# ScalarE in place of VectorE scales the third and fourth query tile's probabilities by the inverse sums

### What does this kernel compute?

```python
h = _layernorm(x) * (1 + ca) + sa
q_latent, kv_latent = h @ wq_down, h @ wkv_down          # 192 and 128 wide
q = concat(q_latent @ wq_up, rope(q_latent @ wq_rope))   # 16 heads, 128 + 64
k = concat(kv_latent @ wk_up, rope(h @ wk_rope))
scores = einsum('bqhd,bkhd->bhqk', q, k) / sqrt(192)
attn = softmax(where(causal_mask, -inf, scores))
x = x + ga * (einsum('bhqk,bkhd->bqhd', attn, kv_latent @ wv_up).reshape(b, l, 2048) @ wo)
x = x + gb * moe(_layernorm(x) * (1 + cb) + sb)          # 16 experts, 4 per token, and a shared one
```

### Which lines change?

ScalarE gets a `normalize` of its own. It scales tiles 2 and 3 (the third and fourth) in place, after both exponentials and ahead of `context_high`; the two calls on VectorE go. Tiles 0 and 1 stay on VectorE.

```diff
@@ ScalarE
+            def normalize(b, k, par, i):
+                act.wait_ge(rsum_ready, at_head(b, k) * TT + (i + 1))
+                nc.scalar.activation(probs[:, par, i, 0:(i + 1) * P], probs[:, par, i, 0:(i + 1) * P], ACT.Copy,
+                                     scale=rsum[:, par, i:i + 1]).then_inc(probs_ready, 1)
+
@@ ScalarE, step with the output projection
                     query_high(b, k + 1, new)
                     exps(b, k, cur, 3)
+                    normalize(b, k, cur, 2)
+                    normalize(b, k, cur, 3)
                     context_high(b, k, j)
                     return
@@ VectorE, step with the output projection
                     query_low(b, k + 1, new)
-                    normalize(b, k, cur, 2)
                     invert(b, k, cur, 3)
                     context_low(b, k, j)
-                    normalize(b, k, cur, 3)
                     return
```

### Where does the old version spend its time?

One profiled execution on the slowest core, in us unless ns is written; L12 is line 12 of the kernel. 1 busy time (PEld: TensorE's weight loads), 2 busy tenths in 40 slices (PEclk: granted clock), 3 DMA queues, 4 the chain that ended last, 5 costly groups with the idle time before them and its releaser, 6 DMA issues. The chain is left out here.

```text
span 2028.8 us, 32333 instructions
## 1 busy us (share of the span) xinstructions
PE 1853.2 (91%) x9892; PEld 1596.2 (79%) x9893; DVE 1083.7 (53%) x2752; ACT 635.7 (31%) x1475; POOL 921.9 (45%) x882
## 2 busy tenths in 40 slices
PE   5879999899989999899958999999799999999991
PEld 4368887788778887788847888888699999999990
DVE  2647786777857787677746654444422222222224
ACT  0224443444434444444421111111223333323330
POOL 0333344643555335643421155532555455656755
PEclk9989999999999999999979999999899999999996
DMA  9521120333112230322145033321453444345987
GB/s 293 194 97 40 58 104 16 127 84 111 51 63 84 73 138 17 109 73 85 70 145 214 32 132 139 142 85 19 153 181 121 166 169 162 126 164 190 217 181 179
DMA packets 113437, 243.72 MB, mean 120 GB/s; under 512 B 23081, under 2 KB 41385, under 8 KB 110142
## 3 DMA queue, kind: packets, MB, share of 16 engines
q1 hardware_dynamic: 85768, 158.35, 23.3%
q0 software_dynamic: 18880, 74.72, 12.8%
q10 hardware_dynamic: 8698, 9.51, 1.7%
HBM read 177.24 MB, written 86.93 MB: 130 GB/s over the span
## 5 line engine op out<-in xcount | busy, mean ns | idle before, releaser
L65 PE MATMUL ps_routed<-wt_hi,h_tile_hi 128*128 x632 | 211.8, 335 | 6.0 <-DVE h_tile_lo L2208 6.0
L67 PE MATMUL ps_routed<-wt_hi,h_tile_lo 128*128 x632 | 205.1, 325 | 0.0
L66 PE MATMUL ps_routed<-wt_lo,h_tile_hi 128*128 x632 | 204.6, 324 | 0.0
L697 POOL TENSOR_TENSOR qr_lo<-qr_full,qr_hi 128x512 fp32r<-128x512 f32 x64 | 83.0, 1297 | 248.7 <-DVE qr_hi L1214 248.7
L822 ACT ACTIVATE pt_hi<-ps_attn 128x128 fp32r<-128x128 f32 (+3 forms) x256 | 110.2, 436 | 249.8 <-PE ps_attn L1001 247.8
L828 ACT ACTIVATE probs<-ps_attn,nmx 128x128 f32<-128x128 f32 (+3 forms) x256 | 134.7, 527 | 131.7 <-DVE nmx L1233 130.8
L703 POOL TENSOR_TENSOR xt<-xt,gated 128x512 f32<-128x512 f32 x64 | 82.2, 1289 | 198.7 <-DVE gated L1362 198.7
L2215 DVE SCALAR_TENSOR_TENSOR act<-ps_routed,slot_weight,silu 128x352 f32<-128x352 f32 x79 | 46.1, 584 | 216.7 <-PE ps_routed L67 216.7
L2079 POOL TENSOR_TENSOR wt_lo<-raw,wt_hi 128x704 fp32r<-128x704 f32 (+1 forms) x105 | 156.6, 1519 | 0.0
L65 PE MATMUL ps_shared<-h_hi,gu_hi 128*128 128x512 f32 x352 | 138.7, 394 | 13.2 <-DMA h_lo<-scratch_h_lo 13.2
L1203 DVE TENSOR_TENSOR pt_lo<-ps_attn,pt_hi 128x128 fp32r<-128x128 f32 (+3 forms) x256 | 122.6, 484 | 51.7 <-ACT pt_hi L822 51.0
(11 more groups left out here) (303 smaller groups left out, 5155.7 us busy)
## 6 DMA issues: line engine op xcount, KB each, us to landing
raw<-in_w_exp POOLq DMA_DIRECT2D x14, 2176.0 KB, 9.3
head_w_in<-scratch_head_w SPq DMA_DIRECT2D x64, 384.0 KB, 3.1
scratch_xs<-in_blank SPq DMA_DIRECT2D x16, 1320.0 KB, 6.6
rows_in<-scratch_xs SPq DMA_DIRECT2D x80, 256.0 KB, 2.7
scratch_xs<-y SPq DMA_DIRECT2D x79, 256.0 KB, 2.0
wmod<-in_wmod ACTq DMA_DIRECT2D x6, 1024.0 KB, 8.9
scratch_head_w<-head_w SPq DMA_DIRECT2D x16, 384.0 KB, 2.8
raw<-in_w_sgu SPq DMA_DIRECT2D x5, 1024.0 KB, 5.4
```

Of the source, the lines that this page charges most:

```text
L65: nc.tensor.matmul(out, w_hi, x_hi, start=start, stop=False)
L66: nc.tensor.matmul(out, w_hi, x_lo, start=False, stop=False)
L67: return nc.tensor.matmul(out, w_lo, x_hi, start=False, stop=stop)
L697: nc.gpsimd.tensor_tensor(qr_lo[:, par, :], qr_full[:, :], r32(qr_hi[:, par, :]), ALU.subtract).then_inc(qr_lo_ready, 1)
```

### What were the times without the change?

| what | before |
|---|---|
| median of 3 runs | 2029.93 us |
| the profiled execution's own time | 2030.63 us |
| its span | 2028.8 us |
| mean granted TensorE clock | 0.969 |
| TensorE matmul busy | 1853.2 us (91%) |
| VectorE busy | 1083.7 us (53%) |
| ScalarE busy | 635.7 us (31%) |
| GpSimd busy | 921.9 us (45%) |
| scaling on VectorE (L1242) | 256 instructions, 134.2 us, mean 524 ns |

### What was expected?

The prediction took TensorE to be the limit in attention, with the head-to-head loop through ctx_hi and ctx_lo deciding the change. Its sum was 2029.9 + 5 (18 late steps) - 1 (relief elsewhere) = 2034 us, range 2026 to 2043 us.

### What happened to the run time?

Change in run time: +0.62%.

| what | before | after |
|---|---|---|
| median (4 runs each, run side by side) | 2029.91 us (2026.85 to 2034.49) | 2044.36 us (2040.32 to 2045.86) |
| ratio after / before | | 1.0062, 95% interval 1.0045 to 1.0079 |
| profiled execution: time, span | 2030.63, 2028.8 us | 2045.86, 2044.0 us |
| VectorE busy / ScalarE busy | 1083.7 / 635.7 us | 1020.1 / 706.8 us |
| attention, 140 us to 1035 (1049) us: TensorE busy | 846.39 of 895 us | 859.65 of 909 us |

Slower by 0.6%. The changed kernel timed once more gave 1.0042 (1.0028 to 1.0056). By these two ratios the loss is 8.5 and 12.6 us, by the medians 10.1 and 14.5 us; the span of the profiled execution above is 15.2 us longer. The scalings moved as meant: 63.6 us left VectorE and 71.1 us came to ScalarE.

What follows compares the result with a forecast made beforehand.

Steps and rivals of the forecast that it cites:

- TensorE is the limit, and the scalings that leave VectorE are worth nothing by their busy time, at most 1 us elsewhere: Attention: TensorE busy 166.60 of 180 us, so moving 128 scalings off VectorE gives back at most 1 us elsewhere.
- In a plain step the transposes start about 0.2 us late: Plain step: ctx_hi runs 677.3 to 677.9, ctx_lo to 678.6, so the second tile's transposes start about 0.2 us late.
- 18 such steps at 0.3 us, 5 us: Steps where GpSimd's splits of wo slow the second tile's scaling ahead of qc_lo: 18 x 0.3 = 5 us lost.
- The 0.4 us put for a step with a later qc_lo: Steps where qc_lo comes later still, as at a group's end: transposes could start 0.4 us late.
- The steps without GpSimd's splits of wo end ctx_lo just in time: Steps in which GpSimd does no splits of wo: ctx_lo still ends just in time, no loss counted.
- other TensorE work stands ahead of the wait where rows are turned or a group is projected: Steps with row transposes and the output projection: 1 to 3 us of other TensorE work precedes the wait.
- In the tail the 1.42 us scaling goes away and ScalarE's longer queue takes the same time, no change: Tails: the 1.42 us scaling holding ctx_lo back goes, ScalarE's longer queue takes the same time; no change.
- The rival, that ScalarE's scalings fit the slack and it ends near 2024 us: Plain steps' 0.79 us slack holds, freed VectorE serves maxima and tails earlier: near 2024 us; faster by over 0.3% given 0.10.

### Why was the prediction right in direction and main mechanism, and short in size?

The main cause is where ctx_hi stands in ScalarE's queue. The change puts two scalings ahead of ctx_hi, ScalarE's copy of a head's context, and ctx_lo and the next head's transposes of the second tile wait for that copy. With ctx_hi put ahead of the scalings, and the same work on the same engine, the kernel took 2027.85 us, 0.9982 of before, against 1.0062 and 1.0042 for the changed kernel in two sets of runs. (A plain step is that of a head with neither an output projection nor turned rows; qc_lo is the low part of the next head's query, which VectorE writes just ahead; a tail is the last step of a batch.) The forecast was 2034 us, 4 us slower than before, in a range of 2026 to 2043 us. The first median, 2044.36 us, lies just above that range; the second, 2040.58 us, and the first ratio applied to 2029.9 us, 2042.5 us, lie within it. A loss of over 0.3% had been given a chance of 0.37, less than the 0.53 for a change within 0.3%, and the range held because it was wide: of the 13.0 us that the traces put into single steps, 4.8 us are in the plain steps that the sum had, 2.0 us in the output projections and 6.4 us in the tails' clock, which it did not have, and the tails' waits cancel (1.2 us less in three, 1.2 us more in the fourth).

*TensorE is the limit, and the scalings that leave VectorE are worth nothing by their busy time, at most 1 us elsewhere.* Nearly right: with ctx_hi first, which leaves only the relief, the kernel gained 0.2%, 3.8 us by the medians.

*In a plain step the transposes start about 0.2 us late.* Right: TensorE waited 0.24 to 0.26 us for ctx_lo there, and the step went from 9.52 to 9.78 us. Counted from the end of qc_lo, ctx_hi started at 0.73 us (forecast 0.63) and ctx_lo ended at 2.03 us (forecast 1.93). The 0.1 us is the fourth tile's scaling: it took 0.73 us and held the queue for 0.63 us, where 0.5 us was put; over all heads such a scaling took 0.72 us and the third tile's 0.61 us. The Trainium skill's page "ScalarE: Activation LUTs", under "What ACT_TABLE_LOAD costs", gives about 280 ns plus 0.833 ns for each element of a row where one operand is a pointer, and about 93 ns of overlap between neighbours; that is an estimate of 600 and 706 ns, and the trace agrees within 3% (medians of 607 and 723 ns). By it the start of ctx_hi would have been forecast 0.1 us later.

*18 such steps at 0.3 us, 5 us.* Right: the 18 were all longer, by 0.24 to 0.29 us, 4.8 us in sum (4.7 us in the second trace). A nineteenth was missed, two steps ahead of the fourth batch's tail, 0.27 us. With ctx_hi first in the plain steps alone the 18 were 1.0 us shorter than before. The 0.4 us put for a step with a later qc_lo, as at the end of a batch, did not come: in the first three batches that step was 0.1 to 0.4 us shorter than before. In the trace of before TensorE's own scores wait for qc_lo there (1.24 us in the third batch), so that the transposes come later with it.

*The steps without GpSimd's splits of wo end ctx_lo just in time, and other TensorE work stands ahead of the wait where rows are turned or a group is projected.* Right where rows are turned (those steps were at most 0.03 us longer); missed at the output projection, by a term of 2 us. The projection needs ctx_lo and starts right behind the scores of the second tile. Before:

```profile
697.22 0.28 PE L67 MATMUL ps_attn<-kr_hi,qr_lo 128*128 128x256 f32 x1
697.34 0.40 PE L1029 MATMUL ps_attn<-wo_hi,ctx_hi 128*128 128x512 f32 x1
697.58 0.40 PE L1030 MATMUL ps_attn<-wo_lo,ctx_hi 128*128 128x512 f32 x1
```

In the changed kernel:

```profile
705.91 0.69 DVE L1212 TENSOR_TENSOR ctx_lo<-ps_attn,ctx_hi 128x512 fp32r<-128x512 f32 x1 [1.27 <-ACT ctx_hi L842]
...
706.52 0.28 PE L67 MATMUL ps_attn<-kr_hi,qr_lo 128*128 128x256 f32 x1
...
706.73 0.49 PE L1038 MATMUL ps_attn<-wo_hi,ctx_hi 128*128 128x512 f32 x1
...
707.06 0.39 PE L1039 MATMUL ps_attn<-wo_lo,ctx_hi 128*128 128x512 f32 x1
```

At the even pace of 0.12 us the projection would start at 706.64. ctx_lo ends at 706.60, and in the plain step the transposes started 0.15 us behind its end; here the start is 706.73, 0.09 us late, and the second matmul follows after 0.33 us and not 0.24 us, another 0.09 us. That is 0.18 us lost, and the list of waits names none of it. Eleven of the twelve such places were 0.13 to 0.22 us longer, and the twelve together 1.95 us. "Just in time" was read to a tenth of a microsecond, the accuracy of an estimate that was itself off by 0.1 us.

*In the tail the 1.42 us scaling goes away and ScalarE's longer queue takes the same time, no change.* This step failed, in two ways. For the waits it held in three batches of four: with the change in the step ahead of the tail alone, those three tails were 0.4 us shorter than before, because GpSimd's last split of wo came sooner (TensorE's wait for it fell from 1.0 to 0.6 us). The fourth batch's tail was 1.1 us longer: no GpSimd work runs there, the scaling on VectorE took 0.42 us and not 1.42 us, and one batch's row had been carried to all. More was lost to what the forecast didn't have at all, the clock.

*Not priced: the granted clock in the tails.* In the changed kernel all four tails fell to 0.50 of full speed, 1.2 GHz, for about 3 us, right behind two waits of 1.74 and 0.59 us in the third; the trace of before holds waits of 1.72 and 1.01 us there and stays at full clock. Comparing the changed kernel with the one that has ctx_hi first in the plain steps alone (2030.28 us, 0.9995), where the tails keep their waits and run at full clock, the four tails are 6.4 us apart in the traces and the plain steps 5.8 us. So a swap in the plain steps took back all that the change cost, half of it in tails whose own code it left alone. That the fall needs the late plain steps isn't so: with only the third tile moved, TensorE waited for ctx_lo in no plain step, the plain steps were 0.5 us shorter in sum than before, and two tails fell; and with ctx_hi ahead of both scalings everywhere one tail fell. It isn't the length of the tail's own waits either, nor the step ahead of it. The traces point to where the waits lie in time: within a trace all changes of the granted clock lie on one even grid of instants, and in 11 of the 14 tails that fell TensorE was idle for longer between two neighbouring instants than in any of the 18 that did not; the other three overlap with these. In the two traces of the changed kernel the falls came at the same place of each tail, to within 0.25 us. What sets the grid against a kernel's tails stays open, and no experiment moved it. The Trainium skill's page "TensorE: Matmul & The Clock Gate", under "What's actually happening", says that the chip watches activity in a window which runs on freely, whatever the kernel does, so that the point where the clock changes depends on where the work happens to lie in it. By that rule a shift of a few tenths of a microsecond, gathered over earlier steps, can move equal waits from a harmless place to a costly one; the traces agree in that equal waits had unequal clocks, and in the even grid of the changes.

*The rival, that ScalarE's scalings fit the slack and it ends near 2024 us,* was wrong for both tiles and right for one: with the third tile alone on ScalarE the kernel took 2029.73 us (0.9992, 0.9982 to 1.0002) and the plain steps lost nothing. ctx_hi then neither waits for the fourth tile's inverse nor stands behind a second scaling.

### What carries over to other kernels?

Before work is moved to an idle engine, look at what it will stand in front of in that engine's queue: here 31% busy said that ScalarE had room, and the chain behind the new work (ctx_hi, ctx_lo, transposes) had 0.79 us of slack. The same move behind ctx_hi was free, and slightly faster than before. Where a step is said to end "just in time", count it as late by the error of the estimate, and read one row for each place that a statement covers, since the batch without GpSimd work behaved unlike the other three.

### What did the runs show of the hardware?

- Equal waits of TensorE (1.74 and 0.59 us; 1.73 and 0.59 us) were followed by half clock in one kernel and by full clock in another; so were 1.71 and 1.02 us in one kernel and 1.72 and 1.01 us in another. What went with the fall was where the waits lay against the even grid on which each trace's clock changes lie (11 of 14 falls parted cleanly from 18 tails without). A fall cost 1.6 us a tail, as much as six late plain steps.
- VectorE's scaling of a 128x256 tile took 0.35 us alone and 0.78 to 1.39 us where a subtraction or addition of 128x512 tiles on GpSimd ran for most of it; beside GpSimd's 128x512 copy alone it took 0.35 to 0.59 us. GpSimd's split of wo took more than 1.35 us in 34 of 64 cases before (1.41 us in the mean) and in 3 of 64 when VectorE no longer scaled the third and fourth tile (1.31 us). ScalarE's scalings took 0.60 to 0.62 us and 0.71 to 0.73 us with or without GpSimd at work.
